# Mixture attention: keys and queries of all heads projected side by side ahead of the masks, and scores issued ahead of later heads' maxima

## What was changed

Queries and keys are projected ahead of the masks, for two heads (keys) or four heads (queries) at a time, with the matmuls of different heads alternating between banks of PSUM and between groups of 32 partitions. ScalarE copies the raw keys to SBUF, and the product with the mask reads the mask from PSUM. The masks no longer go through a transpose: a copy on VectorE (head 0) or GpSimd repeats the mask over 32 features in `kept`, and a matmul with that tile as the stationary operand and the unit matrix as the moving one turns it. The routing weights of the second tile come after the masks. In the loop the scores of head n come ahead of the maxima of head n+2. The numbers of `stay_warm` change: 14 to 1 before the second tile's rows are turned, 10 to 2 before the first maxima, 1 to 4 before the first scores; the one (`amT`) before the transposed masks goes with it. GpSimd's own rows of the residual come after the values of head 2.

```diff
-WARM = dict(start=12, fT=5, fr=3, aT=14, amT=1, aem=1, as0=10, at0=1, aoF=4, tT=4,
+WARM = dict(start=12, fT=5, fr=3, aT=1, aem=1, as0=2, at0=4, aoF=4, tT=4,
             tout=3, eT=9, gate_up=3)
...
+        kept = [sb(f"kept{k}", [P, NT, AR, AD], BF16) for k in range(HSLOTS)]
...
-        b.MK = view(0, 3296, [P, NT, AH, AR])
-        b.MKT = view(0, 3392, [P, T], BF16)
+        b.MK = view(0, 3296, [P, NT, AH, AR], BF16)
...
+        b.KR = [view(0, 4032 + 512 * k, [SHIFT, ARP, T]) for k in range(AH)]
...
+        b.QEB = [view(0, 10192 + 128 * k, [SHIFT, ARP, P], BF16) for k in range(AH)]
+        b.QEP = [shaped(late[0:SHIFT, 512 * k:512 * (k + 1)], (2 * ARP, P)) for k in range(AH // 2)]
...
+        def kept_of(h):
+            return b.MK[:, :, h, :].unsqueeze(3).broadcast_to([P, NT, AR, AD])
...
+                yield
+                projected("ak", b.AK)
+                if i == NT - 1:
+                    queries_low(0)
+                    raw_keys(0)
+                    raw_keys(1)
                 yield
                 act.wait_ge(*K.ready("tensor", ("av", i)))
                 nc.scalar.copy(b.AV[:, i, :, 0:AV], shaped(K.bank(("av", i)), (AH, AV))).then_inc(
                     *K.step("scalar", ("av", i), frees=("av", i)))
-                if i == NT - 1:
-                    for h in range(2):
-                        yield
-                        mom_queries(h)
-                yield
...
+            def queries_low(p):
+                act.wait_ge(*K.ready("tensor", ("aeq", p)))
+                nc.scalar.copy(b.QEBP[p].rearrange("p e t -> p (e t)"), K.bank(("aeq", p))[0:SHIFT, :]).then_inc(
+                    *K.step("scalar", ("qe_low", p), frees=("aeq", p)))
+            def queries(p):
+                act.wait_ge(*K.ready("tensor", ("aeq", p)))
+                nc.scalar.copy(b.QEP[p].rearrange("p e t -> p (e t)"), K.bank(("aeq", p))[0:SHIFT, :]).then_inc(
+                    *K.step("scalar", ("qe", p), frees=("aeq", p)))
+            def raw_keys(h):
+                act.wait_ge(*K.ready("tensor", ("aek", h)))
+                nc.scalar.copy(b.KR[h].rearrange("p e t -> p (e t)"), K.bank(("aek", h))[0:SHIFT, :]).then_inc(
+                    *K.step("scalar", ("raw", h), frees=("aek", h)))
...
             def mom_heads():
-                mom_masks(0)
-                mom_masks(1)
-                mom_queries(2)
-                mom_masks(2)
-                mom_masks(3)
+                queries(0)
+                queries_low(1)
+                queries(1)
                 act.wait_ge(*K.ready("tensor", "ag"))
                 nc.scalar.activation(b.AG[:, :], K.bank("ag"), ACT.Tanh, scale=0.5).then_inc(*K.step("scalar", "thag"))
+                raw_keys(2)
+                raw_keys(3)
+                for p in range(2, AH // 2):
+                    queries_low(p)
+                    queries(p)
                 for n in range(AH):
-                    if n + 3 < AH:
-                        mom_queries(n + 3)
                     for g in range(RH):
                         mom_weights(n, g)
-                    if n + 4 < AH:
-                        mom_masks(n + 4)
+                    if n == 0:
+                        for h in range(HSLOTS, AH):
+                            raw_keys(h)
                 gated_out("aoF_first", 0, A_FIRST)
...
+                def projected(ps, w_t, m):
+                    for k in range(KD):
+                        last = mm(ps[:, own_of(m)], w_t[:, k, own_of(m)], b.AT[:, k, own_of(i)], k == 0, k == KD - 1)
+                    return last
                 yield
                 turn_rows(("aT", i), b.XN[:, i, :], K.ready("vector", ("xn", 4, i)))
-                for n, w_t in (("aq", w_aq), ("ak", w_ak)):
-                    yield
-                    ps = take((n, i))
-                    pe.wait_ge(*K.ready("scalar", ("aT", i)))
-                    pe.wait_ge(loaded["mom"], 16)
-                    for m in range(KD):
-                        for k in range(KD):
-                            last = mm(ps[:, own_of(m)], w_t[:, k, own_of(m)], b.AT[:, k, own_of(i)], k == 0, k == KD - 1)
-                    last.then_inc(*K.step("tensor", (n, i)))
+                yield
+                ps = take(("aq", i))
+                pe.wait_ge(*K.ready("scalar", ("aT", i)))
+                pe.wait_ge(loaded["mom"], 16)
+                projected(ps, w_aq, 0)
+                projected(ps, w_aq, 1).then_inc(*K.step("tensor", ("aq", i)))
+                yield
+                keys = take(("ak", i))
+                projected(keys, w_ak, 0)
                 yield
                 ps = take(("al", i))
                 pe.wait_ge(*K.ready("scalar", ("aq", i)))
                 for k in range(KD):
                     last = mm(ps[:, 16 * k:16 * k + 16], b.AQ[:, k, own_of(i)], w_al.rearrange("p a n -> p (a n)"))
                 last.then_inc(*K.step("tensor", ("al", i)))
-                yield
-                times_rows(take(("av", i)), b.AT[:, :, own_of(i)], w_av).then_inc(*K.step("tensor", ("av", i)))
+                projected(keys, w_ak, 1).then_inc(*K.step("tensor", ("ak", i)))
                 if i == NT - 1:
...
+                    mom_queries(0)
+                    mom_raw_keys(0, 2)
+                yield
+                ps = take(("av", i))
+                mm(ps, b.AT[:, 0, own_of(i)], w_av[:, 0, :], True, False)
+                if i == NT - 1:
+                    mom_masks(0)
+                mm(ps, b.AT[:, 1, own_of(i)], w_av[:, 1, :], False, True).then_inc(*K.step("tensor", ("av", i)))
+            def mom_queries(h):
+                m = RH * AD
+                banks = [take(("aeq", h // 2 + n), VALUE_BANKS) for n in range(2)]
+                pe.wait_ge(*K.ready("vector", "own_queries"))
+                for n in range(2):
+                    if n:
+                        pe.wait_ge(*K.ready("tensor", ("aeq_first", h)))
                     for e in range(ARP):
...
+                        for z in range(2):
+                            r, at = part_of((h + 2 * z + n) % 4), (ARP * n + e) * P
+                            last = mm(banks[z][0:m, at:at + P], w_aeq[r, h // 4, e * m:(e + 1) * m], b.AQO[r, h // 4, :])
+                            if e == ARP - 1:
+                                last.then_inc(*K.step("tensor", ("aeq", h // 2 + z) if n else None))
+                    if n == 0:
+                        K.name_last("tensor", ("aeq_first", h))
+            def mom_raw_keys(h, n):
+                m = RH * AD
+                banks = [take(("aek", h + z)) for z in range(n)]
+                pe.wait_ge(*K.ready("scalar", ("ak", NT - 1)))
+                for e in range(ARP):
+                    for z in range(n):
+                        r = part_of((h + z) % 4)
+                        last = mm(banks[z][0:m, e * T:(e + 1) * T], w_aek[r, h // 4, e * m:(e + 1) * m], b.AK[r, h // 4, :])
+                        if e == ARP - 1:
+                            last.then_inc(*K.step("tensor", ("aek", h + z)))
...
-                m = RH * AD
                 ps = take(("aem", h))
                 if h == 0:
                     stay_warm(ps, "aem")
-                pe.wait_ge(*K.ready("scalar", ("mask_rows", NT - 1)))
+                pe.wait_ge(*K.ready("pool" if h else "vector", ("kept", h)))
                 for e in range(ARP):
-                    last = mm(ps[0:m, e * T:(e + 1) * T], spread[:, 2 * h + e, :], b.MKT[:, :])
+                    for i in range(NT):
+                        last = mm(ps[0:RH * AD, e * T + i * P:e * T + (i + 1) * P],
+                                  kept[h % HSLOTS][:, i, RH * e:RH * (e + 1), :].rearrange("p r d -> p (r d)"),
+                                  identb[:, :])
                 last.then_inc(*K.step("tensor", ("aem", h)))
...
             def mom_heads():
-                mom_masks(0)
+                mom_max(0)
                 mom_masks(1)
-                mom_max(0)
-                mom_operands(2)
+                ps = take("ag")
+                pe.wait_ge(*K.ready("pool", "own_turned"))
+                times_rows(ps, b.ATO, w_ag).then_inc(*K.step("tensor", "ag"))
+                mom_turn_max(0)
+                mom_raw_keys(2, 2)
+                mom_masks(2)
+                mom_queries(HSLOTS)
                 mom_max(1)
-                mom_turn_max(0)
-                mom_masks(2)
-                mom_masks(3)
-                pe.wait_ge(*K.ready("pool", "own_turned"))
-                times_rows(take("ag"), b.ATO, w_ag).then_inc(*K.step("tensor", "ag"))
-                mom_turn_max(1)
                 for n in range(AH):
+                    mom_scores(n)
+                    if n == 0:
+                        mom_turn_max(1)
+                        mom_masks(3)
+                        mom_raw_keys(HSLOTS, HSLOTS)
                     if n + 2 < AH:
                         mom_max(n + 2)
-                    if n + 3 < AH:
-                        mom_operands(n + 3)
```

(117 more changed lines are left out.)

66 lines of the change are left out of this document (18 added, 48 removed).

## What the kernel has to compute

```python
H, D, R, S, K, EV = (8, 32, 6, 2, 2, 2)
q = (hidden_states @ Wq).reshape(b, t, H, D).transpose(2, 0, 1, 3)
k = (hidden_states @ Wk).reshape(b, t, H, D).transpose(2, 0, 1, 3)
v = (hidden_states @ Wv).reshape(b, t, H, DV)
logits = jnp.einsum('hbtd,dn->hbtn', q, Wgate)
scores = jax.nn.softmax(logits.astype(jnp.float32), axis=-1)
w, idx = jax.lax.top_k(scores, K)
w = w / jnp.sum(w, axis=-1, keepdims=True)
idx = idx + S
full = jnp.sum(jax.nn.one_hot(idx, R, dtype=w.dtype) * w[..., None], axis=-2)
full = full.at[..., :S].set(1.0 / S)
full = full / jnp.sum(full, axis=-1, keepdims=True)
rw = full.astype(hidden_states.dtype).transpose(3, 1, 2, 0)
mask = (rw != 0).astype(hidden_states.dtype)
qe = jnp.einsum('hbtd,hde->hbte', q, Wq_exp).reshape(H, b, t, R, D).transpose(3, 1, 2, 0, 4)
ke = jnp.einsum('hbtd,hde->hbte', k, Wk_exp).reshape(H, b, t, R, D).transpose(3, 1, 2, 0, 4)
ve = jnp.broadcast_to(v[None], (R, b, t, H, DV))
qe = qe * mask[..., None]
ke = ke * mask[..., None]
ve = ve * mask[..., None]
attn = jax.nn.softmax(jnp.einsum('rbqhd,rbkhd->rbhqk', qe, ke) / D ** 0.5, axis=-1)
o = jnp.einsum('rbhqk,rbkhd->rbqhd', attn, ve)
o = jnp.einsum('rbthd,rbth->bthd', o, rw)
g = (hidden_states @ Wg).reshape(b, t, H, DV)
o = o * jax.nn.silu(g)
return o.reshape(b, t, VAL_DIM) @ Wo
```

## The kernel as it stood

| what | value |
|---|---|
| time, three runs | 303.7 us (303.05 to 304.08) |
| time of the profiled execution | 304.43 us |
| span in the profile, slowest core (all cores) | 302.7 us (298.3 to 302.7) |
| PE (TensorE matmul) busy | 260.6 us, 86% of the span |
| DVE (VectorE) busy | 195.6 us, 65% |
| ACT (ScalarE) busy | 101.1 us, 33% |
| POOL (GpSimd) busy | 63.9 us, 21% |
| DMA | 24.28 MB, mean 80 GB/s |

### Profiler output for the unedited kernel

The page is one execution under the profiler, slowest core; times in us unless marked ns, Lnnn a source line. Parts: engine busy times, 40 slices in busy tenths (PEclk is TensorE's granted clock), DMA queues, the critical chain, the costliest instruction groups (busy, mean ns, idle before and its releaser), DMA issues.

```text
span 302.7 us, 6154 instructions; the slowest of 8 cores (298.3 to 302.7 us)
## 1 busy us (share of the span) xinstructions
PE 260.6 (86%) x2302; PEld 203.5 (67%) x2302; DVE 195.6 (65%) x534; ACT 101.1 (33%) x235; POOL 63.9 (21%) x96
## 2 busy tenths in 40 slices
PE   6598396789949899999999778978798989999995
PEld 2484384789727466788956234856577659999994
DVE  2899989644583977067785264365438628876776
ACT  1345141332225567952314123413324212111210
POOL 2759900220181000011102236021223010000000
PEclk9689779998986999999989577577759999888989
DMA  6899000000000036000000004822346200770000
GB/s 194 234 268 328 14 0 1 2 0 2 1 1 2 1 112 225 3 2 2 1 1 0 2 0 159 311 86 77 153 158 208 111 0 16 240 253 17 0 2 17
DMA packets 6717, 24.28 MB, mean 80 GB/s; under 512 B 1184, under 2 KB 1440, under 8 KB 6176
## 3 DMA queue, kind: packets, MB, share of 16 engines
q1 hardware_dynamic: 6400, 22.40, 22.5%
q10 hardware_dynamic: 288, 1.49, 1.7%
HBM read 23.70 MB, written 0.13 MB: 79 GB/s over the span
## 4 chain that ended last, share of the span: by engine, by line
PE 59%; DVE 25%; issue 6%; POOL 4%; ACT 2%; DMA 2%; SPq 0%; POOLq 0%; DVEq 0%; ACTq 0%
PE psum L777 53%; DVE area L1519 4%; DVE area L1469 3%; DVE area L1663 2%; DVE area L1347 2%; PE psum L909 2%; PE psum L793 1%; DMA X<-in_x_dram 1%; POOL small_work L1840 1%; DVE H L1803 1%; DMA w_fexp<-area 1%; POOL area L1956 1%; PE psum L1021 1%; DVE area L1475 1%; DVE area L1449 1%
## 5 line engine op out<-in xcount | busy, mean ns | idle before, releaser
L777 PE MATMUL psum<-area 128*64 128x65 f32 (+7 forms) x1248 | 103.4, 283 | 4.4 <-DVE area L1388 1.4
L777 PEld LDWEIGHTS psum<-area 128*64 128x64 f32 (+5 forms) x1248 | 85.6, 156 | 22.3 <-issue 7.9
L1840 POOL TENSOR_TENSOR small_work<-small_work,pw 128x1 f32<-128x1 f32 (+1 forms) x16 | 9.2, 578 | 114.6 <-DVE small_work L1274 80.7
L777 PE MATMUL psum<-identb 128*128 128x512 bf16 x70 | 21.9, 459 | 3.5 <-POOL identb L2022 2.0
L1519 DVE TENSOR_REDUCE area<-psum 128x2 f32<-128x512 f32 x32 | 19.8, 674 | 6.7 <-PE psum L777 6.7
L753 ACT ACTIVATE area<-psum 128x128 f32<-128x128 f32 x34 | 9.4, 277 | 38.3 <-PE psum L777 37.2
L709 ACT ACTIVATE area<-psum 128x512 f32<-128x512 f32 x24 | 12.6, 598 | 25.6 <-PE psum L777 25.6
L616 ACT ACTIVATE area<-psum 128x512 f32<-128x512 f32 x32 | 17.3, 600 | 4.6 <-PE psum L777 4.5
L1663 DVE TENSOR_REDUCE area<-psum 128x2 f32<-128x512 f32 x24 | 15.0, 679 | 5.7 <-PE psum L777 5.7
L909 PE MATMUL psum<-identb,area 128*96 128x128 bf16 x128 | 11.9, 255 | 6.7 <-DVE area L1469 6.5
L777 PEld LDWEIGHTS psum<-identb 128*128 128x128 bf16 x70 | 7.7, 112 | 14.4 <-issue 5.8
(11 more groups left out here) (281 smaller groups left out, 426.7 us busy)
## 6 DMA issues: line engine op xcount, KB each, us to landing
area<-in_experts_dram SPq DMA_DIRECT2D x31, 384.0 KB, 4.6
w_mamba<-in_mamba_dram SPq DMA_DIRECT2D x1, 2816.0 KB, 13.7
w_mamba<-in_mom_dram SPq DMA_DIRECT2D x1, 2440.0 KB, 10.9
w_fexp<-in_fexp_dram SPq DMA_DIRECT2D x1, 2056.0 KB, 21.1
w_w_in<-in_w_in_dram ACTq DMA_DIRECT2D x1, 1288.0 KB, 8.2
w_w_in<-in_experts_dram SPq DMA_DIRECT2D x3, 384.0 KB, 4.8
w_ctx<-in_ctx_dram SPq DMA_DIRECT2D x1, 512.0 KB, 3.6
w_rot<-in_rot_dram SPq DMA_DIRECT2D x1, 512.0 KB, 15.7
```

The source lines that it names most:

```text
L777: return nc.tensor.matmul(out, lhsT, rhs, start=first, stop=last)
L1840: nc.gpsimd.tensor_tensor(out, base, pw[:, 0:out.shape[-1]], ALU.pow).then_inc(*K.step("pool", name))
```

## Expected

Ahead of the heads TensorE waits for a chain of small steps; inside them it is close to the limit. Gains of 2.7 + 5.3 + 3.0 = 11.0 us, of 303.7 us, give 292.7 us, range 287.5 to 299.0.

## On the chip

Change in run time: -7.5%.

The changed kernel took 281.8 us (median of four runs, 278.9 to 286.7) against 303.7 us: 0.925 of the time before, with a 95% interval of 0.917 to 0.933. The gain is 21.9 us, twice the 11.0 us forecast, and the time lies outside the range of 287.5 to 299.0 us. The profiled execution took 278.87 us, its slowest core 277.1 us. In many executions of the experiments all cores of one die or of both had a lower granted clock throughout and took about ten us more; times, spans and stages of the experiments are therefore given for executions and cores where this was not so.

The account below looks back on a forecast made before the run.

Parts of the forecast that it names:

- Thirteen warm matmuls ahead of the second tile's rows go, 2.7 us.: Before the second tile's rows are turned: 13 of 14 warm matmuls (3.20 us together) go, 2.7 us counted of 3.0.
- From the choice to the first maxima 5.3 us are gained.: From the choice that decides the masks to the scores for the maxima: 9.8 us become 4.5, gaining 5.3 us.
- From the first maxima to the first scores there is no gain.: This 12.25 us stage ahead of the heads: queries of four more heads are done in it, so no gain expected.
- In the heads TensorE's idle time falls, 3 us.: Loop over eight heads: projections done ahead and scores issued first take back about 3 us of TensorE's idle time.
- The projections moved out of the loop: Loop over the heads: projections done ahead, counted with scores issued first in the about 3 us taken back.
- The strongest way to the other side: 160 to 235 us: with 20 warm matmuls fewer, clock 0.55 instead of about 0.7, kernel about 309 us; slower 0.07.

## Afterwards

### Why the prediction was wrong

The direction was right and the size was half of the measured one: 11.0 us were forecast, 21.9 us came (25.5 us between the two profiled executions, whose stages are compared here).

**The main cause is TensorE's clock in the loop over the heads and just ahead of it, and the work that no longer runs there at half speed.** Before, TensorE needed 39.7 busy us for the heads at a mean granted clock of 0.69 (four cores). Such a stretch, at a granted clock of 0.50, followed each wait of 1.4 to 1.8 us, in which the scores waited for banks of PSUM (the memory into which TensorE writes) that VectorE's reduction of later maxima held. That the clock, not the wait, is the cost is shown by adding work: 40 matmuls of no use put ahead of the scores of five heads made the heads 4.7 us shorter and the kernel 4 us faster (294.5 and 295.5 us against 298.7 and 299.5 us for the kernel before on the same chip). The Trainium skill, "TensorE: Matmul & The Clock Gate", section "A second HAM failure mode: psum-queue depth-cycling", tells of a kernel whose cycling through PSUM banks leaves TensorE idle for moments between groups, so that its clock goes back and forth between half and full; the trace of the kernel before agrees, with waits of 1.40 to 1.77 us and a clock of 0.50 behind each.

Step by step:

- "Thirteen warm matmuls ahead of the second tile's rows go, 2.7 us." On the way to the turn, right: TensorE turned the rows 2.6 to 3.4 us after they were ready before (four cores) and 0.06 us after. For the kernel as a whole most of it was no gain: with the old numbers of warm matmuls (matmuls of no use that keep TensorE busy) put back in the changed kernel, four cores took 56.6 us from the rows to the last head's scores, against 54.3 us in the changed kernel and 55.8 us in the changed kernel with an unused fill at its start, since three of those four came to the first scores at full clock. The warm matmuls that go are 19 on balance, not the 20 that the prediction counts, and taking them out gained only about 1 to 2 us in all.
- "From the choice to the first maxima 5.3 us are gained." Nearly right: this term and the one above were to give 8.0 us together and gave 6.7. The size hangs on the clock: 10.0 us from the rows to the first maxima where it stayed at 1.00, 13.3 us where it was 0.74.
- "From the first maxima to the first scores there is no gain." This step failed: 12.5 us became 6.5. I had counted the work and left the clock and the queue as they were. Before, TensorE was busy for 10.1 us of the stage at a clock of 0.57 to 0.76 and idle for 2.4 us; after the change it is busy for 6.4 of the 6.5 us, at full clock. The first scores also stood behind the maxima of head 2 and the projections of head 3; with the order alone changed in the kernel before, which puts both behind them, the stage took 8.9 to 9.7 us on five cores and 11.0 on one.
- "In the heads TensorE's idle time falls, 3 us." This step failed most: the gain was 9.8 us, and none of it was idle time (6.2 us before, 6.8 after, four cores). I read 2.9 us of idle time in a window of ten us as the price of the waits. The price was the clock, 0.59 in the window of ten us beside it and 0.69 over the heads, which the prediction named only as the state of things.
- The projections moved out of the loop were counted only as idle time taken back. That they become cheaper too was put at nothing, and this failed as well. Eight heads' projections take 1.54 us each at full clock one after another, 12.3 us, and about 6.3 us side by side. What the heads' 9.8 us are made of can be estimated. Before, the work at full clock is 29.9 us less the 2 us named above, about 28 us, and the clock costs the rest of 39.7 us, 11.7 us. After, TensorE is busy for 29.3 us; one core, busy for 28.5 us, spent 8.4 of them at half speed, which is 4.2 us too much and leaves about 24.3 us of work, so the clock still costs 5.0 us. The gain is thus 3.7 us of work and 6.7 us of clock, less 0.6 us of more idle time. The Trainium skill, "TensorE: Matmul & The Clock Gate", section "Part 3: Packing small matmuls — row/col tiling", says that matmuls on different groups of 32 rows run at the same time in one array; the trace agrees, with 16 key matmuls of four heads in 1.12 us where the 8 query and key matmuls of one head took 1.54 us one after another.
- A term was missing: 2.9 us ahead of the block. In the kernel before GpSimd fills a pattern of ones at the start, which the change no longer needs. The fill slowed VectorE's first scaling of the rows, 2.3 us instead of 1.0, and all that follows. Put back unused in the changed kernel, it lengthened the way to the second block from 69.7 to 71.4 us. The rest, about 1.2 us, is as large as the spread between cores and is not explained.
- The strongest way to the other side, half speed through all the heads for want of warm matmuls, did not happen: the clock in the heads rose to 0.77 to 0.86. Ahead of them it happened in part, with 0.74 from the rows to the first maxima on four of eight cores.

Either of two parts of the change is nearly enough in the loop. With the projections out of it, maxima ahead of scores cost 2.6 us (38.7 against 36.1 us); with the projections in it, the new order alone makes the heads 31.8 to 35.9 us long instead of 45.9.

What stays open is what makes the clock fall. With the maxima ahead of the scores and the projections just behind them, nearly all waits were only 0.3 to 0.5 us long, and yet the clock was 0.61 and 0.64 on two cores, the heads took 47.6 us and the spans were those of the kernel before. That the scores took banks which later maxima had just filled explains the long waits of the kernel before; it does not by itself explain the clock.

### What to carry to other kernels

Where the granted clock of a stretch is well below 1, price a wait of TensorE by the clock beside it, not by its idle time: compare the busy time of the same matmuls at both clocks, and ask for each wait whether it is for data or for a bank that another engine's later work holds. Count how many banks a loop takes between one use and the next, and issue the work that frees banks late behind the work that needs them now. Matmuls on few partitions are worth issuing side by side on different groups, since they cost about half here (6.3 against 12.3 us), and constants that nobody reads yet should not be filled beside the first steps of the chain.

### What the runs showed of the hardware that was not expected

- Work of no use made the kernel faster: 40 matmuls more, heads of 41.0 us instead of 45.7.
- The length of a wait alone does not tell whether the clock falls. In the changed kernel a wait of 1.27 us ahead of 195.25 us (core 4) was not followed by a fall, the clock being 1.00 from 182 to 204 us; in the kernel before a wait of 1.40 us was followed by one to 0.50, and with the projections behind the scores 18 us ran at half speed with waits of 0.3 to 0.8 us. The loops of the last two have projections on a single group of 32 partitions in them, but so has the loop with the new order alone, which held 1.00 on two of six cores and 0.89 on the others, through a wait of 1.33 us too.
- Cores of one execution differ in this: from the rows to the first maxima of the changed kernel the clock was 1.00 on the four cores of one die and 0.74 on the four of the other, with the same program, 10.0 against 13.3 us. With the pattern of ones put back unused, it was 1.00 on one core of eight.
- VectorE's scaling of two tiles of 128x256 f32 took 2.32 us beside GpSimd's bf16 fill and 1.00 us without it. The Trainium skill, "GPSIMD Engine Reference", section "8. Key points", says that the two engines share their interfaces to SBUF and that they contend there when VectorE's instruction runs in a two-port mode or reads two inputs from SBUF. The trace agrees that the two engines contend; which of the two cases this scaling is, no run here shows.
